# Re-ordering one core's instruction streams in a macaron block, with two accumulator banks for the down product

**Profile.** One profiled execution on the slowest core, in us unless ns is written; L12 is line 12 of the kernel. 1 busy time (PEld: TensorE's weight loads), 2 busy tenths in 40 slices (PEclk: granted clock), 3 DMA queues, 4 the chain that ended last, 5 costly groups with the idle time before them and its releaser, 6 DMA issues.

```text
span 910.3 us, 15656 instructions
## 1 busy us (share of the span) xinstructions
PE 896.9 (99%) x6258; PEld 400.4 (44%) x6258; DVE 622.0 (68%) x935; ACT 472.8 (52%) x640; POOL 295.3 (32%) x510
## 2 busy tenths in 40 slices
PE   7999999999999999999999999999999999999998
PEld 5566455544544444323545322235442222355445
DVE  7993446767889789779887877877867670353221
ACT  2562432143246432777432688873269989731340
POOL 4778452224135440131640011143301101433340
PEclk9999999999999999999999999999999999999999
DMA  8000041032000060000003300000000000000000
GB/s 286 1 1 1 1 97 20 2 80 38 1 2 1 1 117 1 1 1 3 1 1 86 54 2 1 2 1 1 1 25 1 1 1 2 1 1 1 24 1 23
DMA packets 19816, 20.20 MB, mean 22 GB/s; under 512 B 3104, under 2 KB 18464, under 8 KB 19744
## 3 DMA queue, kind: packets, MB, share of 16 engines
q1 hardware_dynamic: 18096, 17.77, 8.7%
q10 hardware_dynamic: 1648, 1.44, 0.5%
HBM read 12.78 MB, written 6.29 MB: 21 GB/s over the span
## 4 chain that ended last, share of the span: by engine, by line
PE 93%; DVE 2%; ACT 2%; issue 1%; DMA 0%; ACTq 0%; DVEq 0%
PE ps L1044 13%; PE ps L1229 13%; PE ps L1046 13%; PE ps L1045 13%; PE ps L1061 13%; PE ps L1189 8%; PE ps L1213 8%; PE ps L1062 6%; ACT inter L664 2%; PE ps L1031 1%; PE ps L1160 1%; PE ps L1201 1%; PE ps L1152 1%; PE ps L1140 1%; PE ps L1148 0%
## 5 line engine op out<-in xcount | busy, mean ns | idle before, releaser
L979 DVE TENSOR_REDUCE sg<-ps 128x2 f32<-128x1024 f32 (+3 forms) x320 | 329.6, 1060 | 74.3 <-PE ps L1189 49.2
L664 ACT ACTIVATE inter<-ps 128x1024 f32<-128x1024 f32 (+3 forms) x320 | 266.6, 909 | 107.5 <-PE ps L1213 105.1
L546 POOL TENSOR_TENSOR inter<-wreg,inter 128x512 f16<-128x512 f32 x112 | 130.2, 1167 | 201.0 <-ACT inter L634 200.9
L556 POOL TENSOR_SCALAR_AFFINE_SELECT inter<-inter 128x128 f32<-128x128 f32 x256 | 67.1, 293 | 324.0 <-ACT inter L664 323.9
L1061 PE MATMUL ps<-wd,inter 128*128 128x512 f16 x512 | 170.2, 380 | 0.0
L680 ACT ACTIVATE wreg<-ps,gelu_in 128x512 f32<-128x512 f32 x100 | 68.6, 686 | 192.5 <-PE ps L1046 192.4
L1229 PE MATMUL ps<-inter,v 128*17 128x512 f32 (+3 forms) x1280 | 145.0, 533 | 0.3 <-DVE oT L601 0.3
L815 DVE SCALAR_TENSOR_TENSOR wreg<-ps,kappa,wreg 128x512 f32<-128x512 f32 x116 | 86.5, 747 | 85.4 <-PE ps L1046 81.5
L1062 PE MATMUL ps<-wd,inter 128*128 128x256 f16 x512 | 139.6, 273 | 0.0
L1213 PE MATMUL ps<-qreg,kreg 50*128 50x512 f16 (+3 forms) x640 | 103.9, 350 | 1.8 <-ACT inter L664 1.0
L1189 PE MATMUL ps<-kreg,qreg 48*128 48x512 f16 (+3 forms) x640 | 101.3, 349 | 1.0 <-DVE sg L979 0.4
(11 more groups left out here) (136 smaller groups left out, 836.8 us busy)
## 6 DMA issues: line engine op xcount, KB each, us to landing
qk_split<-oT SPq DMA_DIRECT2D x4, 1024.0 KB, 4.1
kreg<-qk_split SPq DMA_DIRECT2D x24, 128.0 KB, 4.4
qreg<-qk_split SPq DMA_DIRECT2D x24, 128.0 KB, 6.9
xres<-in_L_attn_x SPq DMA_DIRECT2D x3, 512.0 KB, 8.8
out_x<-xres SPq DMA_DIRECT2D x3, 512.0 KB, 3.0
kreg<-in_L_ffn_gate_W_packed SPq DMA_DIRECT2D x4, 256.0 KB, 5.5
kreg<-in_L_ffn_up_W_packed ACTq DMA_DIRECT2D x4, 256.0 KB, 7.2
kreg<-in_L_ffn_down_W_packed SPq DMA_DIRECT2D x1, 1024.0 KB, 9.6
```

The lines of the kernel that those rows point to most:

```text
L546: pool.tensor_tensor(inter[:, 1, u, :], prod_ring[:, u % 3, :], inter[:, 0, u, :], ALU.subtract).then_inc(s_inter, 1)
L664: act.activation(p_slot(pair)[:, :, 0:w // EDGE, :], ps[:, 512 * b:512 * b + 1024].rearrange("p (a k q) -> p a k q", a=2, q=EDGE)[:, :, 0: ...
L979: dve.tensor_reduce(m_part[:, r, part, col:col + 9:8], both[:, :, 0:width], AX.X, ALU.max).then_inc(s_slot_read, 1)
```

**Old kernel.**

- median of three runs: 912.02 us (911.92 to 912.03)
- the profiled execution: 912.08 us, span 910.3 us
- TensorE (PE) busy: 896.9 us, 99%
- VectorE (DVE) busy: 622.0 us, 68%
- ScalarE (ACT) busy: 472.8 us, 52%
- GpSimd (POOL) busy: 295.3 us, 32%
- chain that ended last: PE 93%, DVE 2%, ACT 2%, issue 1%
- granted TensorE clock, mean: 0.998

**Reference program.**

```python
x = x + 0.5 * ffn(layernorm(x), gate_W_packed, gate_scales, up_W_packed, up_scales, down_W_packed, down_scales)
x = x + attn(layernorm(x), w_project, w_out)
x = x + 0.5 * ffn(layernorm(x), gate_W_packed, gate_scales, up_W_packed, up_scales, down_W_packed, down_scales)

def ffn(xt, ...):                       # 2048 hidden
    Wg, Wu, Wd = dequant(...), dequant(...), dequant(...)
    gate, up = xt @ Wg.T, xt @ Wu.T
    gelu = tanh(0.79788 * (gate + 0.044715 * gate ** 3)) * gate * 0.5 + gate * 0.5
    return (gelu * up) @ Wd.T

def attn(x, w_project, w_out):          # 16 heads of 16, causal
    q, k, v = split(x @ w_project.T)
    return softmax(mask(q @ k.T / 4)) @ v @ w_out.T
```

**Patch.** Four things. The FIRST strings of chunk 0 are written anew: VectorE normalises three quarters of the chunk ahead of the second decode and not behind it, TensorE does two weight groups ahead of the first gate product and not four, and has 41 fillers and not 44. The first gate product is done as two halves of 256 tokens, the first of which waits only for the low part of the first half of the input. The down product takes two PSUM banks in turn, not four. SyncE issues the copy of q and k at the second qk item, not at the v item behind it. The strings of PLAN are all written anew for this (one of eleven is shown); the number of items is the same, and few items change their stretch: in the stretch of attention chunk 0 there are 21 maxima items where there were 18, in that of chunk 1 38 where there were 41, of chunk 2 54 where there were 59, of chunk 3 50 where there were 47.

```diff
--- before.py
+++ after.py
@@ -177,14 +177,14 @@
         groups = [(("gate", "up", "down")[m], 2 * q + a) for m, q in pieces for a in range(2)] + \
                  [("proj", j) for j in range(3)] + [("out", 0)]
         W_BANKS = 3
-        PV_BANK, DOWN_BANKS = 4, 4
+        PV_BANK, DOWN_BANKS = 4, 2
 
         FIRST = {
-            "tensor": ("iiiiiiiiiiiiriiiiiiiieiiiiiiiiwwiiiiiiiixxxxiiiiiiiiwwgguwugwgwuggwugwuuwwuwrggugegwuwwu"
-                       "gwwugwuugwwguwwuwwgwwuww"),
-            "scalar": "wxxwwwghggwwwhgghwwhwghgwgghwwgwhhgwwhhggwwghwhgwwwwhwhwwwhghw",
-            "vector": "dSSSASGPKdYYYYlXXdllldpxdlpldplplsdpldlplRdplplsdplpdllspslTpOldlplllplllpllpl",
-            "gpsimd": "drdddldldllddldllllddldlllllln",
+            "tensor": ("iiiiiiiiiiiiriiiiiiiieiiiiiiiiiiiiiiiixwxxwxiiiiigwgwguwugwwuuwggwwgugugrwwguguuwwguwwwu"
+                       "wgwgguwegwuwuwwwuuwww"),
+            "scalar": "wxxwgwwgwhwwggwhggghwghhwwghwghgwwhwwwggwgwhhwhwwhgwgwwhhwwhwh",
+            "vector": "dSSASSGPKYYYdYXlXdlldlpdplllpdpxdllpdpsTlsRpllpdllpdlpldlpldOlplllpplllpllplss",
+            "gpsimd": "drddddldldldllllddldldllllllln",
         }
 
         def first_letters(engine):
@@ -221,31 +221,31 @@
                     for q in range(TPC) for part in range(c + 1) for hp in range(2)]
 
         PLAN = (
-            ("fffffnffffffft4fffffnq4q6fffffv4ffffffffffm4m6fm2m4m6fm2m4m6ffmt2fm5fm6m2m4fm2m4ffm4m0m6mfff"
-             "m5ffm0m4m6fm0m4m6f"),
...
+            ("fnfffnfft4fffffq4ffffq4ffffffffffffffffm4m6fffm2m4m6fm2m4m6fffmfm5ffm2m4m6fm2m4m6fm2m4fmv6f"
+             "t2fm5fm6m2m4fm2m4nm6"),
+            ("fffffm4m6mft4ffq6q4fm7fm4m6fm4m6fnfm4m6ffm4m6fmv4fffm5fm4m6ffm4m6fm4m6ffm4m6fm4m6ffm4m6ffm4"
+             "m6ffm4m6mfffm5m2m6m4ft2ffs4m2m6fm2m4m6ffm2m4m6ffm2m4s6fm2m6s4fm4s2fs6ms2fm5f"),
...
@@ -432,7 +432,7 @@
                              xres[:, D * a:D * b].rearrange("p (n d) -> p n d", d=D)).then_inc(s_store, 16)
 
             for kind, n, u, at in order:
-                if kind == "v":
+                if kind == "qk" and u == 1:
                     spread(n)
                 elif kind == "rows":
                     load_maxima(n)
@@ -1091,8 +1091,11 @@
                         if n >= 2:
                             pe.wait_ge(s_gelu, n)
                         if n == 0:
-                            pe.wait_ge(s_xl, 1)
-                            gate(0)
+                            for half, low_ready in enumerate((s_xl_first, s_xl)):
+                                pe.wait_ge(low_ready, 1)
+                                last = three_passes(bank(0, HALF, HALF * half), wg, slice(0, P),
+                                                    tok=slice(HALF * half, HALF * half + HALF))
+                            last.then_inc(s_gate, 1)
                         else:
                             gate(n)
                     elif letter == "u":
```

More of the change, by code:

```diff
@@ L248, in macaron_block @@
-            "fc5c4fffc5ffffffffffffffc5c4fc5c4ffc5c4fc5c4ffc5fffffnfffffffft0fffff",
+            ("fnfffnfft4fffffq4ffffq4ffffffffffffffffm4m6fffm2m4m6fm2m4m6fffmfm5ffm2m4m6fm2m4m6fm2m4fmv6f"
+             "t2fm5fm6m2m4fm2m4nm6"),
+            ("fffffm4m6mft4ffq6q4fm7fm4m6fm4m6fnfm4m6ffm4m6fmv4fffm5fm4m6ffm4m6fm4m6ffm4m6fm4m6ffm4m6ffm4"
+             "m6ffm4m6mfffm5m2m6m4ft2ffs4m2m6fm2m4m6ffm2m4m6ffm2m4s6fm2m6s4fm4s2fs6ms2fm5f"),
+            ("s2m6ppm0s2s6e5s2m0m6ppm0s6s2e5m6s0s2pm0m2s6ps0m6s2pps0m6s2e5s0m6s2ps0m6s2e5s0s2m6pm0m2s6e5s0"
+             "m6s2pmps0s2e5m7s0m2pm0s6pppm2"),
@@ new lines, in macaron_block @@
+            ("m6fc5c4nffm6m4ffc7ffc5c4t6c5fc4ffc5fc4c5fc4fq6q4ffm6m4fc7fm4m6ffm4m6ffm4m6fnffm4m6fmffm5m6m2"
+             "m4ft6v2fm4m6m2fm4m6s2ffm2m4s6fm2m6fs2m4m6fm2m4ffm2m6s4fm2m4s6fm6s2fm4m2m6mffs2"),
+            ("ps6m5m2s0ps6m2s0ps6m2s0pm6s0s2ps0s2m6pm0s6m2s0pps6m2s0ps6m2ps0s6m2e5m0s2m6ps0m2s6pm0s2s6ps2"
+             "m0s6ps2m6s0s2pps6m0e5s2m0s6pm2s0ps6s2m0e5s6m0m2ps6s0e5s2m6s0pm2s0s6ps0s6s2mpppm5s0m6s2e5s0m6"
+             "s2ps0m6ps2m0s6e5m2s0m6ps2m6s0pm2s6s0pm6s0s2pm0ppm2"),
+            ("m6fc5fc4ffm4m6ffm4m6fffm4m6fc5c4fc5fm6m4fnfc7fc5fm6m4ffc7c5c4fc7ffm4m6mfc5ft6ffm5m6fm4m6ffm2"
+             "m4m6fm2m4m6nfq2q4ffm2m6s4fm2m4s6fm2s6m4ffm2s6m4fm2m6m4ffs2s6m4fm2m4m6ffs2ms4t6v2m5"),
@@ new lines, in macaron_block @@
+            ("pm0s6s2ps0m6ps2m0s6ps2m0s6ps2m0s6pm2s0ps6m2m0pm2s0s6ps0m2s6ps0s6m2s0pps6s2m0ps6m0s2ps6m0s2e5"
+             "s6m0m2ps0s6m2ps0m2s6ps0m2s6ps0m2s6ps0m2s6ps0m2s6ps0m6s2ps0m2s6pps0s2m6e5s0m6s2pm0s6pm2s0s6p"
+             "m2s0pm6s2s0e5s6m2s0ps6m2s0pms6s2m5m0ps6m2s0e5s6s2m0pm6s2s0ps2s0m6s2pm0s6pps2s0s6e5m2s0pm6s2"
+             "s0m6ps2m6s0ps2m6s0ps2m6ps0m2s6ps0m2pm6s0s2e5s6m0s2pm6s0s2pm0m2s6pppm6"),
+            ("fc5ffc4ffm4m6ffc5fm6m4fc7c6fm4m6fffc5c4c7c6ffm4m6ffm4m6fffm4m6mffc5c4fc5ffm5ffm4fm2m6m4fffm2"
+             "m4m6ffm2m4m6ffm2s4m6ffns2s4m6fs2m6m4ffm2m4s6fm2s6s4ft2"),
@@ new lines, in macaron_block @@
+            ("s6s0ppm6s2ps0m6s2ps0m6ps2s0m6e5s2s6m0ps2m0s6ps2m0s6ps2m0s6ps2m0s6ps2m0s6ps2m0s6pm2s6s0ps6s0"
+             "m2s6pm0s2mps6ps0s2m5m6ps0m6s2ps0m6s2ps0m6s2ps0m6s2ps0m6s2pm0m6s2m0s6ps2m0s6ps2m0s6ps2m0s6ps2"
+             "m0s6ps2m0s6ps2m0s6ps2m0s6s2m6s0pm2s6pps0s2m6e5s0m6s2ps0m6pm2s0m6ps2m0s6m2s0ps6m2s0pm6s2ps0m6"
+             "s2ps0m6s2ps0m6s2ps0m6s2ps0m6ms2ps0s6s2m5ps0s6ps2s0s6s2s0ppps6s2e5s0s6pps0s2s6pps0s2e5s6s0s2p"
+             "ps6s0e5s2s6s0pps2s6e5s0s2s6pps0s2ps6s0ps2s6ps0ppp"),
@@ L249, in macaron_block @@
+            "fffc5fc5ffc5fffc5c4ffc5fc5c4fc5fffc5c4fc5fffffffffnffffffffft2fffffff",
             "ffffffffffffffffffffffffffffffffffffffffffffffff",
```

**Effect.** The edit hardly moved the run time (-0.35%).

The changed kernel takes 909.13 us (median of 7 runs, 908.03 to 909.62), the kernel before beside it 912.11 us (911.92 to 912.57): 3.0 us less, ratio 0.9965, 95% interval 0.9954 to 0.9976. The profiled execution took 908.75 us with a span of 907.0 us. The same kernel timed again later on another occasion took 907.97 us against 912.12 us, ratio 0.9952 (0.9938 to 0.9966); what is known of the difference stands with the experiments.

A forecast was written before the change was run, and what follows sets the result against it. The prediction took TensorE to bound the kernel, with only gaps to be won: 0.8 us at the start of chunk 0 and 1.2 us from smoother hand-overs, -2.0 us in sum, giving 910.0 us, range 907.6 to 912.6.

The forecast's parts named there:

- 0.8 us in chunk 0: In the first 20 us, VectorE's new order lets the first half gate product start earlier, 0.8 us gained.
- 1.2 us behind it: Over the whole kernel, two down banks with the new order smooth hand-overs into and out of attention, estimated 1.2 us.
- short hidden gaps: At hand-overs into and out of attention, short hidden gaps lie beside idle time; no separate size given.
- Idle time in attention is there to be won: TensorE idles 1.61 us in the attention window 700 to 800; the 1.2 us estimate was set against this.
- Chunk 0 starts its first gate product at 16.4 us: In chunk 0, the first half product starts at about 16.4 with two weight groups transposed, a state reached at 17.24 before.
- The price of a normalisation: In VectorE's new chunk 0 order, three normalisations ahead of the decode were to end at 13.1 us.
- VectorE was to reach this work at 10.98 us: In chunk 0, VectorE's decode and normalisations began at 10.98 us before; the new order was timed with the same kinds of work.
- VectorE, which was to set the start: In the first 20 us, VectorE's work was claimed to set when TensorE starts the first gate product.
- A part of it may be lost again behind the start: Behind the first gate product, part of the 0.8 us may be lost if VectorE's decoding doesn't keep up; no size given.
- The early copy removes no wait: The early copy of q and k was seen to remove no wait; no gain was counted.
- two down banks cost nothing: In the down phases, two banks cost nothing while a residual takes less than the next 128 tokens' down product.

**Why the prediction was right, and where it was not.**

The forecast was 910.0 us, 2.0 us faster, made of 0.8 us in chunk 0 and 1.2 us behind it; measured were 909.13 us, 3.0 us faster. The time fell in the range, but both terms were mis-sized and neither came about as told. The main cause of the gain is what was changed behind chunk 0, the new order together with two down banks and the early copy, which were not taken apart: with the old chunk 0 put back the kernel still took 2.7 us less than before (909.41 against 912.14 us), and in the traces the stretches behind chunk 0 are 2.7 us shorter in the changed kernel.

- *The order behind chunk 0 is worth 1.2 us, by smoother hand-overs and closed gaps.* Right in direction; this is the term that was mis-sized, it measured 2.7 us. Visible waits behind 90 us fell by 0.9 us only (3.4 to 2.5 us). What the forecast touched on as short hidden gaps and gave no price is TensorE's change between 128-row matmuls and the 48-row, 50-row or narrow ones of attention, mostly 86 to 96 ns each and never shown as idle: 1295 ns for a gate product before another product, 1391 ns before a 48-row item. The new order has 503 such changes and not 517, and with each item charged what it usually takes before such a follower its items take 1.2 to 1.5 us less. That the price is real was shown by 16 pairs of maxima torn apart in the old order: 32 changes more cost 2.9 us charged in that way, and 4.8 us in all. That the 14 changes bring the 1.2 to 1.5 us was worked out from the traces, not run by itself.
- *Idle time in attention is there to be won.* Not as idle time where it was pointed at: the window 700 to 800 kept it (1.61 and 1.55 us), while attention 3, which covers most of it, gained 0.9 us by ten fewer changes of shape, with the time of the items that moved between stretches taken out. More came in attention 0 and 1 with the feed-forward stretches behind them (-1.3 and -1.8 us). It isn't a sum of gaps either. The longest wait of TensorE there, 1.2 us for VectorE's division, was taken by itself by moving the waiting item two feed-forward items later: 913.09 us and so 1.0 us slower in the median, of which the trace shows 0.6 us in that stretch, where the wait came back at the next maxima (1.2 us, for VectorE again). The new order has three maxima tiles fewer in that stretch; that this is what shortened the wait is not shown.
- *Chunk 0 starts its first gate product at 16.4 us with two weight groups done, as it would at 17.24 before, 0.8 us gained.* It started at 15.85 us, which is 1.4 us by that count, and 0.56 us was left at the end of chunk 0. Three steps failed here. The price of a normalisation was taken as 0.7 us from rows in which GpSimd decodes at the same time; ahead of the decode it takes 0.35 us. VectorE was to reach this work at 10.98 us as before and reached it at 10.34 us, as a 3x3 product of the scale maxima, which the new string puts a little earlier, took 0.37 us and not 1.06 us. And VectorE, which was to set the start, stood idle for 1.38 us ahead of its first half of the input: 16 fillers stand in TensorE's queue in front of the input, end at 11.95 us at their slow speed and hold back input that is ready at about 10.7 us. The first two made the start earlier and the third later; that it still came near 16.4 us is luck.
- *A part of it may be lost again behind the start.* It was: from the first gate product to the first down product TensorE lost 0.9 us more than before, most of it at 58 to 65 us, where its products and weight transposes come late behind VectorE's low parts. It lost the same when the gate product started at 14.36 us, so this is the price of the new strings and not of the earlier start.
- *The early copy removes no wait, two down banks cost nothing.* Open: neither was tried alone. The code takes the two banks in turn behind chunk 0 only; in chunk 0 each 128 tokens keep a bank of their own.

Why two timings of the changed kernel differ (3.0 and 4.1 us faster) stays open in part. The start can move the time by 1.5 us: with the same instructions in chunk 0 the 16 fillers took 1.97 us in one trace and 3.67 us in another, and chunk 0 ended at 90.68 or 92.17 us. But the trace with 1.97 us is of the kernel that had only the new chunk 0, and both traces of the changed kernel have 3.67 us. The new chunk 0 alone was worth 1.3 us in the median (910.81 against 912.14 us).

**What to carry to other kernels.**

When an engine is 99% busy, add up the distances from start to start by item and by stretch of the program, in both traces; behind chunk 0 they repeat to 0.03 us from run to run, so 0.1 us can be placed. Charge each item by what follows it: keep matmuls of one shape of the array together, since going in and out cost 0.18 us here with no idle time shown. A wait for an engine that is behind isn't a gap that moving the waiting item closes. And look at what a long run of fillers stands in front of, for their duration can double; that fewer of them help was not shown here (908.08 against 907.97 us).

**What the runs showed of the hardware.**

A tiny VectorE instruction can last as long as a GpSimd one that runs beside it. In the kernel before a 3x3 product took 1.06 us (timeline, two engines):

```profile
6.79 2.07 POOL L494 TENSOR_TENSOR v<-oT,sg 128x512 f32<-128x512 f16 x2 [4.26 <-DVE oT L766]
...
7.81 1.06 DVE L773 TENSOR_TENSOR amax_diag<-ident,amax_top 3x3 f32<-3x3 f32 x1
```

and in the changed kernel, where it comes 0.27 us earlier, 0.37 us:

```profile
6.84 2.07 POOL L494 TENSOR_TENSOR v<-oT,sg 128x512 f32<-128x512 f16 x2 [4.32 <-DVE oT L766]
...
7.54 0.37 DVE L773 TENSOR_TENSOR amax_diag<-ident,amax_top 3x3 f32<-3x3 f32 x1
```

GpSimd's two instructions take 1.06 us each. In the changed kernel the product ends at 7.91 us, just behind the first of them (7.90 us); in the kernel before it ends at 8.87 us, just behind the second (8.86 us). By the "Trainium skill", page "SBUF — State Buffer", section "Who interferes with whom", a VectorE instruction with two SBUF inputs contends with a GpSimd instruction that reads SBUF, and whichever issues first has the shared ports for the whole instruction while the other is blocked. Both traces agree: the product that took 1.06 us started at 7.81 us, just behind GpSimd's second instruction (7.80 us), and the one that took 0.37 us started at 7.54 us, within the first. So a shift of 0.27 us in the order moved the result by 0.96 us, and a duration read from a trace holds only beside the same neighbour.

TensorE's clock: from 18.5 us on products ran at one speed in all traces (216 ns a step), while between 5 and 15 us the same fillers took 109 or 213 ns a step. The granted clock goes with it. In the kernel before, the record of the clock begins at 5.99 us with 1.00, has 0.50 from 9.40 us on, soon after 2.15 us in which TensorE stood idle (to 8.92 us), and 1.00 again from 12.81 us on; the fillers took 109 ns, then 213 ns, then 109 ns. Its window of 10 to 12 us, and the same window of the changed kernel (the column behind GpSimd's is the granted clock):

```profile
10.00:12.00 2.00, 2.00 (x12) 2.00 (x11) 1.75 (x10) 0.03 (x1) 0.92 (x1) 0.50 1.02 414
```

```profile
10.00:12.00 2.00, 2.00 (x12) 2.00 (x11) 1.85 (x9) 0.00 (x0) 0.29 (x1) 1.00 1.03 417
```
